# Zero products ahead of the first tile, two gate groups in the attention banks, one constant load, and new instruction orders

## What was changed

TensorE begins with 1 + 20 products of a zeroed gate buffer into an attention bank. The gate groups of tile 4 are put in the two attention banks, one in each, and a common table says which group must have left a bank. The three constant loads on ScalarE's queue become one on SyncE's (identity, gamma and beta), and the two scalar constants are written by GpSimd. The quarters of a group may come in any order. The orders of all engines are new; `T_AV = 16` leaves the attention outputs of all tiles in `P_C`.

```diff
+T_AV = 16
+IN_C = {('f0', 4): 0, ('f1', 4): 1}
...
 PE_ORDER = """
-xnT.0 f0_0.0 xnT.1 f0_1.0 xnT.2 f0_0.1 xnT.3 f0_1.1 f0_0.2 f0_1.2 f0_2.2 f0_2.1 f0_3.2 f0_0.3 f0_1.3 f0_2.0 f0_3.0
-f0_3.1 f0_2.3 f1_0.1 f0_3.3 f1_0.2 f1_1.2 f1_0.3 f1_1.3 f1_1.1 f1_2.1 xnT.4 f1_2.3 f1_0.0 f1_1.0 f1_3.1 f1_2.0 f1_2.2
-f1_3.2 f0.4 f1_3.3 f1_3.0 f1.4 q0.3 q0.0 q0.2 q0.1 q1.3 q1.0 q1.1 q1.2 qT.0 qT.3 q1.4 q0.4 k1.0 k1.2 qT.1 v0.1 k0.0
...
+wu.1 wu.20 xnT.0 f0_0.0 xnT.1 f0_2.0 f0_2.1 xnT.3 xnT.2 f0_3.0 f0_0.1 f0_1.1 f0_1.2 f0_3.2 f0_1.0 f0_0.2 f0_3.1 xnT.4
+f0_2.2 f0_1.3 f0_2.3 f1_0.2 f0_3.3 f1_1.2 f1_0.3 f0_0.3 f1_1.1 f0.4 f1_0.1 f1_3.1 f1_2.1 f1_3.0 f1_2.2 f1_3.2 f1_1.0
+f1_0.0 f1_2.3 f1_2.0 f1_1.3 f1_3.3 f1.4 q0.3 q0.0 q0.2 q0.1 q1.3 q1.0 q1.1 q1.2 qT.3 q1.4 qT.0 q0.4 k1.0 qT.1 k1.2
...
 ACT_ORDER = """
-sg.0 lnx.0 rsx.0 xnTe.0 lnx.1 lnx.2 rsx.1 rsx.2 sg.4 lnx.3 rsx.3 sg.1 lnx.4 rsx.4 xnTe.1 sg.5 xnTe.2 sg.2 xnTe.3 sg.3
-si0.2 si0.0 si0.1 sg.6 si0.3 sg.7 xnTe.4 si1.1 si1.2 si0.4 si1.3 si1.0 si1.4 sq0.3 sq0.0 lq0.3 sq0.2 eq0.3 lq0.0 eq0.0
...
+lnx.0 sg.0 rsx.0 xnTe.0 lnx.1 lnx.3 rsx.1 rsx.3 lnx.4 rsx.4 lnx.2 sg.2 rsx.2 xnTe.1 sg.3 sg.1 xnTe.3 sg.4 xnTe.2 sg.5
+sg.6 si0.0 si0.2 si0.1 xnTe.4 sg.7 si0.3 si0.4 si1.1 si1.2 si1.4 si1.3 si1.0 sq0.3 sq0.0 lq0.3 eq0.3 lq0.0 sq0.2 eq0.0
...
 DVE_ORDER = """
-bn.0 agg.0 bn.1 xn.0 bn.2 agg.1 agg.2 bn.3 xn.2 agg.3 bn.4 xn.1 agg.4 wr.0 xn.3 xn.4 wr.1 wr.4 wr.3 wr.6 wr.2 wr.13
-wr.7 wr.5 wr.11 rq0.3 wr.8 rq0.0 wr.14 mq0.3 mq0.0 rq0.2 rq0.1 wr.15 mq0.2 rq1.3 mq0.1 rq1.0 wr.12 rq1.1 mq1.0 mq1.3
...
+bn.1 bn.0 agg.0 xn.0 bn.4 bn.3 agg.1 agg.3 bn.2 agg.4 xn.1 agg.2 wr.0 xn.3 xn.2 xn.4 wr.3 wr.1 wr.4 wr.2 wr.5 wr.6
+wr.13 wr.11 wr.8 wr.7 rq0.3 rq0.0 wr.14 mq0.3 rq0.2 mq0.0 rq0.1 wr.15 mq0.2 wr.12 rq1.3 mq0.1 rq1.0 rq1.1 mq1.3 wr.9
...
 POOL_ORDER = """
-gs.0 wm.0 ws.0 wm.1 ws.1 wm.4 ws.4 wm.3 ws.3 wm.6 ws.6 wm.2 ws.2 wm.13 ws.13 wm.5 ws.5 wm.7 ws.7 dv0.15 wm.11 ws.11
...
+wm.0 gs.0 ws.0 wm.3 ws.3 wm.1 wm.4 ws.4 ws.1 wm.2 wm.5 ws.2 ws.5 wm.6 wm.11 ws.6 ws.11 wm.13 wm.7 ws.7 ws.13 dv0.15
...
 SP_ORDER = """
-x.0 stf.0 x.1 x.2 stf.4 x.3 x.4 stf.1 stq.0 stf.5 stf.2 stf.3 stq.1 stq.4 stf.6 stq.3 stf.7 stq.6 stq.2 stq.13 stq.7
-stq.5 stq.11 stq.8 stq.14 x.5 stq.15 stq.12 stq.10 stq.9 c.1 dP.0 dv.1 dv.0 dP.1 dP.2 da.0 dv.2 dP.3 da.1 dq.5 y.0
...
+cg.0 x.1 x.0 stf.0 x.4 x.3 x.2 stf.2 stq.0 stf.3 stf.1 stf.4 stf.5 stf.6 stq.3 stq.1 stq.4 stf.7 stq.2 stq.5 stq.6
+stq.13 stq.11 stq.8 stq.7 stq.14 stq.12 x.5 stq.15 stq.9 stq.10 c.1 dP.0 dv.1 dv.0 dP.1 da.0 dP.2 dv.2 dP.3 da.1 dq.5
...
+    in_a = [k for k in groups if k not in IN_C]
+    bank_a = {k: i % 4 for i, k in enumerate(in_a)}
+
+
+    taken, before = {}, {}
+    for name, t in pe:
+        k = (name[:2], t) if name[:2] in DENSE else (name, t)
+        if k in bank_a:
+            banks = [f'a{bank_a[k]}']
+        elif k in IN_C:
+            banks = [f'c{IN_C[k]}']
+        elif k in bank_t:
+            banks = [f't{bank_t[k]}']
+        elif name == 'sc' or (name == 'av' and t < T_AV):
+            banks = ['c0', 'c1']
+        elif name == 'av':
+            banks = ['t0', 't1']
+        else:
+            continue
+        if k not in before:
+            before[k] = sorted({taken[b] for b in banks if b in taken})
+            taken.update({b: k for b in banks})
     normed = [(n[1:], t) for n, t in act if n[0] == 's' and n[1:] in QK]
     slot_sq = {k: i % 2 for i, k in enumerate(normed)}
...
-        eye = E(nc.sbuf_tensor("eye_sb", [128, 128], BF16))
+        eyegb = E(nc.sbuf_tensor("eyegb_sb", [128, 68], F32))
+        eye = eyegb[:, 0:64].bitcast(BF16)
+        gb4 = eyegb[:, 64:68]
...
+        def bank_of(n, t):
+
+            if (n, t) in IN_C:
+                c = IN_C[(n, t)] * 512
+                return P_C[:, c:c + 512]
+            return P_A[bank_a[(n, t)]][:, :]
+
+        def av_half(t, r):
+
+            return P_C[:, r * 512:(r + 1) * 512] if t < T_AV else P_T[r][:, :].bitcast(F32)
...
+                if name == 'cg':
+                    sync.dma_start(out=eyegb[:, :], in_=eyegb_d).then_inc(eyegb_loaded, 16)
...
+            gpsimd.memset(cst[:, 0:1], EPS).then_inc(cst_set, 1)
+            gpsimd.memset(cst[:, 1:2], 0.0).then_inc(cst_set, 1)
...
+            vector.memset(g_sb[NG - 1][:, :], 0.0).then_inc(zero_set, 1)
...
-            scalar.dma_start(out=cst[:, :], in_=cst_d).then_inc(cst_loaded, 16)
-            scalar.dma_start(out=eye[:, :], in_=eye_d).then_inc(eye_loaded, 16)
-            scalar.dma_start(out=gb4[:, :], in_=gb4_d).then_inc(gb_loaded, 16)
-
-            wait_once(scalar, cst_loaded)
+            wait_set(scalar)
             scalar.activation(out=unused[:, :], in_=cst[:, 0:1], func=AF.Exp, bias=cst[:, 1:2])
...
+            def free(k):
+
+                for n, t in before[k]:
...
+            def e_wu(n):
+                wait_zero(tensor)
+                for _ in range(n):
+                    ins = tensor.matmul(out=P_C[:, 0:512], lhsT=g_sb[NG - 1][:, 0:128], rhs=g_sb[NG - 1][:, 0:512],
+                                        start=True, stop=True)
+                return ins
...
-                if part in ('', '0'):
-                    free_a((n, t))
+                if part in ('', parts.get((n, t), [''])[0]):
+                    free((n, t))
...
```

More of the change, by code:

```diff
@@ L45 @@
[L45 to L49, removed]
@@ new lines @@
+f0_2.2 f0_1.3 f0_2.3 f1_0.2 f0_3.3 f1_1.2 f1_0.3 f0_0.3 f1_1.1 f0.4 f1_0.1 f1_3.1 f1_2.1 f1_3.0 f1_2.2 f1_3.2 f1_1.0
+f1_0.0 f1_2.3 f1_2.0 f1_1.3 f1_3.3 f1.4 q0.3 q0.0 q0.2 q0.1 q1.3 q1.0 q1.1 q1.2 qT.3 q1.4 qT.0 q0.4 k1.0 qT.1 k1.2
+qT.2 v0.1 k0.0 k0.2 k1.1 v0.4 kT.0 k0.4 kT.2 qT.4 sc.0 k1.3 k0.1 v1.0 sc.2 k1.4 v1.1 k0.3 kT.1 v0.0 kT.4 sc.1 xnT.5
+v1.2 v0.2 av.0 kT.3 q0.5 sc.3 k1.5 q1.5 av.1 p0.0 p1.0 f1.5 av.2 f0.5 k0.5 sc.4 v0.5 p1.1 p0.1 v1.4 v1.5 p1.2 v1.3
+sc.5 p0.2 v0.3 av.4 f0.6 q1.6 v1.6 av.3 q0.6 k0.6 k1.6 v0.6 p1.3 p0.4 k1.7 f1.6 sc.6 p0.3 p1.4 q1.7 k0.7 q0.7 v1.7
@@ new lines @@
+av.6 v0.7 f1.7 av.5 f0.7 p0.6 p1.6 q0.8 sc.7 p1.5 p0.5 q1.8 k0.8 k1.8 v1.8 f0.8 f1.8 v0.8 av.7 q0.9 q1.9 sc.8 k0.9
+k1.9 v1.9 p0.7 av.8 f0.9 v0.9 f1.9 p1.7 q0.10 sc.9 q1.10 k0.10 k1.10 v0.10 p0.8 v1.10 p1.8 av.9 f1.10 f0.10 q0.11
+sc.10 q1.11 k0.11 k1.11 v1.11 p0.9 v0.11 f0.11 p1.9 av.10 f1.11 q0.12 sc.11 q1.12 k0.12 k1.12 p0.10 v1.12 p1.10 av.11
+f0.12 f1.12 v0.12 q0.13 sc.12 q1.13 k0.13 v1.13 k1.13 k0.14 k1.14 v0.13 av.12 f1.13 q1.14 sc.13 v0.14 f0.13 q0.14
+p0.11 k0.15 q0.15 k1.15 v1.15 q1.15 sc.14 p0.12 v1.14 av.13 p1.11 f0.14 v0.15 av.14 p1.12 f1.14 sc.15 p0.13 p1.14
@@ L54 @@
+p0.14 PT.15 p1.13 av.15 f1.15 aT.15 f0.15 p3.15 p0.15 p2.15
 """
 ACT_ORDER = """
[L58 to L61 removed]
@@ L62 @@
[L62 to L66, removed]
@@ new lines @@
+sg.6 si0.0 si0.2 si0.1 xnTe.4 sg.7 si0.3 si0.4 si1.1 si1.2 si1.4 si1.3 si1.0 sq0.3 sq0.0 lq0.3 eq0.3 lq0.0 sq0.2 eq0.0
+sq0.1 lq0.1 lq0.2 eq0.2 sq1.3 eq0.1 sq1.0 lq1.3 sq1.1 eq1.3 lq1.0 eq1.0 lq1.1 sq1.2 eq1.1 sq1.4 lq1.2 eq1.2 sq0.4
+lq1.4 eq1.4 sk1.0 lnx.5 lq0.4 eq0.4 lk1.0 sk1.2 ek1.0 rsx.5 vE0.1 lk1.2 ek1.2 sk0.0 lk0.0 sk0.2 lk0.2 ek0.0 sk1.1
+ek0.2 lk1.1 vE0.4 kTe.0 ek1.1 sk0.4 kTe.2 lk0.4 ek0.4 ex1.0 sk1.3 ex0.0 lk1.3 sk0.1 lk0.1 ek1.3 vE1.0 ek0.1 sk1.4
+ex0.2 vE1.1 lk1.4 ex1.2 ek1.4 kTe.1 sk0.3 vE0.0 lk0.3 kTe.4 ek0.3 ex1.1 ex0.1 vE1.2 xnTe.5 vE0.2 kTe.3 sq0.5 ex0.3
@@ new lines @@
+ex1.3 lq0.5 sk1.5 eq0.5 sq1.5 lk1.5 ek1.5 lq1.5 eq1.5 si1.5 si0.5 sk0.5 ex0.4 ex1.4 lk0.5 vE0.5 ek0.5 vE1.4 lnx.6
+rsx.6 vE1.5 vE1.3 ex0.5 ex1.5 vE0.3 lnx.7 si0.6 sq1.6 rsx.7 lq1.6 eq1.6 vE1.6 sq0.6 lq0.6 sk0.6 eq0.6 lk0.6 ek0.6
+sk1.6 vE0.6 lk1.6 ek1.6 lnx.8 rsx.8 sk1.7 lk1.7 ek1.7 si1.6 ex0.6 ex1.6 sq1.7 sk0.7 lq1.7 eq1.7 lk0.7 sq0.7 ek0.7
+vE1.7 lq0.7 eq0.7 vE0.7 si1.7 si0.7 sq0.8 lq0.8 ex0.7 eq0.8 lnx.9 rsx.9 sq1.8 ex1.7 sk0.8 lq1.8 lk0.8 eq1.8 sk1.8
+lk1.8 ek0.8 ek1.8 si0.8 si1.8 vE1.8 vE0.8 dv.8 x.11 lnx.10 sq0.9 rsx.10 lq0.9 sq1.9 eq0.9 ex0.8 ex1.8 sk0.9 lq1.9
@@ new lines @@
+eq1.9 sk1.9 lk0.9 ek0.9 vE1.9 lk1.9 ek1.9 x.12 si0.9 vE0.9 dv.9 lnx.11 si1.9 rsx.11 sq0.10 ex0.9 lq0.10 sq1.10 eq0.10
+ex1.9 sk0.10 lq1.10 eq1.10 lk0.10 sk1.10 ek0.10 vE0.10 lk1.10 ek1.10 vE1.10 si1.10 x.13 dv.10 si0.10 lnx.12 rsx.12
+ex0.10 sq0.11 sq1.11 ex1.10 lq0.11 sk0.11 eq0.11 lq1.11 eq1.11 sk1.11 lk0.11 ek0.11 lk1.11 ek1.11 vE1.11 x.14 vE0.11
+dv.11 si0.11 si1.11 lnx.13 sq0.12 ex0.11 ex1.11 rsx.13 sq1.12 lq0.12 eq0.12 lq1.12 sk0.12 eq1.12 x.15 sk1.12 lk0.12
+ek0.12 lk1.12 ek1.12 vE1.12 lnx.14 si0.12 si1.12 rsx.14 vE0.12 sq0.13 ex1.12 dv.12 ex0.12 lq0.13 sq1.13 eq0.13 lq1.13
@@ L77 @@
+sk0.13 eq1.13 vE1.13 lk0.13 ek0.13 sk1.13 lk1.13 sk0.14 ek1.13 lk0.14 sk1.14 ek0.14 lk1.14 lnx.15 vE0.13 rsx.15 dv.13
+ek1.14 si1.13 sq1.14 ex0.13 ex1.13 lq1.14 vE0.14 eq1.14 si0.13 sq0.14 lq0.14 eq0.14 sk0.15 sq0.15 lk0.15 ek0.15 lq0.15
+sk1.15 eq0.15 lk1.15 ek1.15 vE1.15 sq1.15 ex0.14 lq1.15 eq1.15 ex1.14 vE1.14 dv.14 si0.14 vE0.15 dv.15 ex1.15 ex0.15
 si1.14 PTe.15 si1.15 aTe.15 si0.15
@@ new lines @@
+wr.13 wr.11 wr.8 wr.7 rq0.3 rq0.0 wr.14 mq0.3 rq0.2 mq0.0 rq0.1 wr.15 mq0.2 wr.12 rq1.3 mq0.1 rq1.0 rq1.1 mq1.3 wr.9
```

(126 more changed lines are left out.)

96 lines of the change are left out of this document (20 added, 76 removed).

## The computation

```python
    xn = _layernorm(x, axis=-1)          # x: 4 x 4096 x 1024, float32
    s = _L0_attn_ref(xn, ...)            # windows of 64 tokens, 16 heads of 64:
        qkv = xw @ W_qkv                 #   1024 -> 3072
        q, k = _layernorm(q), _layernorm(k)          # over each head's 64
        attn = softmax(einsum(q * 8 / 64, k))
        out = einsum(attn, v) @ W_proj + b_proj
    g = _silu(einsum(xn, sign(weight)))  # 1024 -> 1024
    x = x + s * g
```

## The kernel as it stood

| | |
|---|---|
| median of 3 runs | 338.25 us (337.55 to 341.3) |
| span of the profiled execution | 336.0 us (cores 332.5 to 336.1 us) |
| that execution's own time | one of the launches like the three above; only its span is on record |
| TensorE busy | 306.2 us, 91% |
| VectorE, ScalarE, GpSimd busy | 238.4, 192.1, 107.7 us |
| first TensorE instruction | 13.19 us |
| mean DMA rate, 10 to 40 us | 321 to 340 GB/s |

### Its profile

One profiled execution on the slowest core, in us unless ns is written; L12 is line 12 of the kernel. 1 busy time (PEld: TensorE's weight loads), 2 busy tenths in 40 slices (PEclk: granted clock), 3 DMA queues, 4 the chain that ended last, 5 costly groups with the idle time before them and its releaser, 6 DMA issues.

```text
span 336.0 us, 7937 instructions; the slowest of 8 cores (332.5 to 336.1 us)
## 1 busy us (share of the span) xinstructions
PE 306.2 (91%) x2456; PEld 142.9 (43%) x2456; DVE 238.4 (71%) x387; ACT 192.1 (57%) x370; POOL 107.7 (32%) x101
## 2 busy tenths in 40 slices
...
DMA packets 77577, 52.99 MB, mean 158 GB/s; under 512 B 67424, under 2 KB 69728, under 8 KB 77024
## 3 DMA queue, kind: packets, MB, share of 16 engines
...
HBM read 29.92 MB, written 8.39 MB: 114 GB/s over the span
## 4 chain that ended last, share of the span: by engine, by line
PE 61%; DMA 12%; DVE 10%; issue 7%; ACT 3%; SPq 3%; POOL 2%; ACTq 1%; DVEq 0%; POOLq 0%
PE P_A L756 56%; DMA a_sb<-wqk 5%; DMA stage<-wqk 4%; DVE qkn L452 3%; DMA qT_sb<-qkn 2%; DVE sumsq L441 2%; DVE wmean_sb L515 2%; PE P_C L812 2%; PE P_C L781 2%; SPq L329 2%; DMA kT_sb<-qkn 1%; PE P_T L765 1%; ACT E_sb L641 1%; POOL wqkv_sb L399 1%; SPq L310 1%
## 5 line engine op out<-in xcount | busy, mean ns | idle before, releaser
L756 PE MATMUL P_A<-wqkv_sb,xnT 128*128 128x512 bf16 x768 | 174.1, 380 | 2.0 <-DVE qkn L452 1.0
L756 PEld LDWEIGHTS P_A<-wqkv_sb,xnT 128*128 128x128 bf16 x768 | 72.8, 98 | 88.7 <-issue 5.1
L408 POOL TENSOR_TENSOR s_bf<-s_bf,g_sb 128x512 bf16<-128x512 bf16 x30 | 35.0, 1171 | 187.3 <-DVE s_bf L509 173.1
L441 DVE TENSOR_REDUCE sumsq<-sq_sb 128x8 f32<-128x512 f32 x64 | 43.4, 679 | 32.5 <-ACT sq_sb L597 32.4
L756 PE MATMUL P_A<-wfs_sb,xnT 128*128 128x512 bf16 x256 | 60.5, 385 | 2.2 <-ACT xnT L590 1.2
L756 PE MATMUL P_A<-wproj_sb,at_sb 128*128 128x512 bf16 (+1 forms) x264 | 59.1, 373 | 1.0 <-ACT sq_sb L597 0.9
L597 ACT ACTIVATE sq_sb<-P_A 128x512 f32<-128x512 f32 x64 | 37.9, 592 | 29.5 <-PE P_A L756 25.5
L452 DVE TENSOR_TENSOR qkn<-P_A,rstd 128x512 bf16<-128x512 f32 x64 | 43.6, 683 | 4.3 <-ACT rstd L609 4.2
L756 PEld LDWEIGHTS P_A<-wproj_sb,at_sb 128*128 128x128 bf16 x264 | 25.0, 98 | 30.2 <-issue 3.2
L756 PEld LDWEIGHTS P_A<-wfs_sb,xnT 128*128 128x128 bf16 x256 | 24.4, 99 | 31.1 <-issue 4.2
L414 POOL TENSOR_TENSOR x_sb<-s_bf,x_sb 128x512 f32<-128x512 bf16 x30 | 35.5, 1190 | 3.2
...
## 6 DMA issues: line engine op xcount, KB each, us to landing
...
```

The lines of the kernel that those rows point to most:

```text
L408: ins = gpsimd.tensor_tensor(out=s_bf[t % 2][:, c], in0=s_bf[t % 2][:, c], in1=g_sb[t % NG][:, c], op=ALU.mult)
L441: return vector.tensor_reduce(out=sumsq[t % RS][:, i * 8:(i + 1) * 8], in_=sq_sb[slot_sq[(g, t)]][:, :].rearrange("p (h d) -> p h d", d=64 ...
L756: ins = tensor.matmul(out=P_A[bank_a[(n, t)]][:, 0:hi - lo], lhsT=src[:, k * 128:(k + 1) * 128], rhs=w[:, k * 512 + lo:k * 512 + hi], star ...
```

## Measured

New time over old: 1.0074, so slower.

The changed kernel takes 342.21 us (median of 9 runs, 340.84 to 342.95). The kernel before, over nine runs beside it, took 340.39 us (337.55 to 342.97). The ratio is 1.0074, with a 95% interval of 1.0047 to 1.0101. The ratios, and the means over launches further down, leave out launches in which one die showed a lower granted clock and ran longer, so a ratio is not that of the two medians. So the change made the kernel slower by about 0.7%, some 2.5 us, where a gain of 2.2 us was forecast.

A forecast was written before the change was run, and what follows sets the result against it. The prediction took TensorE, busy for 91% of the span, to bound the kernel once it runs. Both halves of the start, pace and weight supply, were to move by about 2 us: 338.25 - 2.0 - 0.2 = 336.0 us, range 332.8 to 339.3.

The forecast's parts named there:

- The later orders nothing net: Steady part after the start: the new later orders were to save nothing net, TensorE's own work there being the same.
- Zero products let the first tiles run at the faster pace, 2.0 us less: TensorE's first transposes and products, 19.37 to 23.59 us: 4.22 us of work was to take 2.2 us at the later pace.
- The first q weights come 2.4 us sooner: Weight supply before the q products at 41.97 us: one reduction of 1.22 us replaces three ahead of the last piece.
- The way to the other side: Start and steady part: x tiles reordered, pace lost before first transposes, new waits on DMA transposes; then about 340.5 us.
- the tenths forecast for the gate groups in the attention banks: Gates placed in the attention banks were to save some tenths, entered as 0.2 us in the forecast sum.

## Looking back

### Why the prediction was wrong

The change made the kernel slower by 0.74% (0.47 to 1.01%), about 2.5 us; forecast were 2.2 us less. The main cause is the new instruction orders, those from tile 8 on above all. With these orders put into the kernel of before and nothing else changed, it took 341.59 us against 338.83; the ratio is 1.0106 (1.0059 to 1.0153). In that stretch TensorE waits for PSUM banks that VectorE has yet to empty of normed q and k, in the changed kernel 3.6 us on the median core where it was 0.3, and for the scaled k tile, 1.0 to 1.5 us where it was none. From the score products of tile 8 to the end the median core took 145.1 us against 140.0. With the old orders put back from there on, the median core took 334.5 us (mean over launches), with the new ones 338.8 and in the kernel before 335.4.

- **"The later orders nothing net."** This step failed, and it decided the sign. The forecast took what follows the start as TensorE's own work that moves with it, because the work is the same. But the waits are not: from the score products of tile 8 on they grew from 1.2 to 4.8 us on the median core. One kind comes with the later orders alone. Behind the old start, TensorE wanted a bank at 216.2 us whose normed q VectorE finished at 216.5, and stood for 0.43 us; such waits for VectorE sum to 2.5 us there. The other kind needs the orders ahead of tile 8 as well. Right behind the score products of tile 8 the normed q was done 4.7 us after they began, before 2.5 us, and its bank was wanted after 4.0 us in both. A second maximum of the scores ahead of it in VectorE's list is 0.6 us of that, and ScalarE's square of that q, which came 1.6 us later beside TensorE's work, the rest: TensorE stood for 0.79 us. Behind the old start the same list, with both maxima ahead, had the normed q done after 3.1 us and no wait. The Trainium skill ("TensorE: Matmul & The Clock Gate", section "Architectural detail") says that ScalarE and VectorE take their instructions strictly first in, first out. The trace agrees, as the normed q starts only behind both maxima, and a swap in the list is paid by whoever waits behind it.
- **"Zero products let the first tiles run at the faster pace, 2.0 us less."** The faster pace did come, 3 to 6 us after the first zero product, and was lost again. TensorE then had 3.1 to 5.5 us of nothing to do before the first tile; the first transposes still ran fast on four of the eight cores (0.61 us for eight), the first pair of real products took 1.01 us as before, and the granted clock was 0.50, which is 1.2 GHz, from 12 to 15 us on until 22 to 25 us, on two cores until 29 us. The condition that the prediction set (that the pace is kept until real work comes) was not met, and the numbers at hand showed the gap: 9 us of zero products in a wait of 13.2 us leave more than 4 us. The Trainium skill ("TensorE: Matmul & The Clock Gate", section "What's actually happening") says that the slow clock is TensorE's resting state and that activity lifts it. The traces agree: the pace rose with the zero products and fell in the idle time behind them, so a warm-up pays only if it runs into the work. With 32 more zero products in the gaps the clock stayed up until 20 to 27 us on seven cores and then fell in a thin stretch: 343.7 us, no gain. Without any zero products the changed kernel took 342.08 us, the same within the intervals (1.0101, 1.0043 to 1.0159, against 1.0074, 1.0047 to 1.0101).
- **"The first q weights come 2.4 us sooner."** They came 0.5 us sooner: GpSimd's last subtraction for the first q half ended at 40.4 us on the median core, before at 41.0. Before, only two of the eight cores waited for it, 0.3 us each. The first q product moved from 41.9 to 41.7 us on the median core, 41.3 without the zero products. The second half came later: its last piece at 49.5 us, before at 48.4, and its first product at 50.0 us, before at 49.4. On two cores TensorE waited 1.5 us for GpSimd's subtraction there, on others up to 1.8 us for VectorE or ScalarE. On the slowest cores GpSimd was busy 18.2 of 20 us from 40 to 60 us before, 18.8 after: an earlier first piece does not shorten its chain of subtractions. The step looked at the first four pieces and not at the four behind them.
- **The cores.** The time is the slowest core's, and the forecast had no term for that. It is not what made the changed kernel slow: over its nine launches the slowest core came 1.8 us behind the median core, in the kernel before 2.1 us. It did matter in two other kernels. With the zero products and the one constant load on the old orders the slowest core came 3.7 us behind, and with the new start and the old later orders 4.1 us, which took away what the median core had gained.
- **The way to the other side** was given as 340.5 us, with the pace lost in the gap and new waits in the steady part. Both came true, except that the waits are for VectorE and not for the DMA transposes. It was named and then not counted: the range ended at 339.3 us, and the kernel took 342.21. Part of that distance is the base: over the nine launches beside it the kernel before took 340.39 us, where the forecast started from 338.25.

What stays open: the new later orders cost 2.6 us behind the old start and 5.1 us behind the new one. Some 1.3 us of the difference are the waits right behind the score products of tile 8; why ScalarE's square comes late there, and the rest, was not tried. Nor was it split which of TensorE's, ScalarE's and VectorE's later orders costs most, and the tenths forecast for the gate groups in the attention banks were not measured by themselves. The zero products with the one constant load cost something by themselves on the old orders, 342.18 us, a ratio of 1.0078 (1.0012 to 1.0144), as much as the whole change; most of it went between the first q product and tile 8, and why is not known. In the changed kernel the zero products can be left out without any gain. The changed kernel with the old later orders came to a ratio of 1.0032 (0.9968 to 1.0095), so that nothing says the new start is worth having.
